# Causal self-attention of a decoder on Trainium2: query and key stacks of the late head pairs through a DRAM scratch instead of replication matmuls

## The chip, the cores and the metric

One Trainium2 chip, 8 cores. All cores run the same program; two cores share one of the four sequences of the batch (each computes the first layer for its whole sequence, and its own half of the rows later). The metric is the device time in microseconds of the slowest core. There is no exchange between the cores.

## The reference

A decoder of two layers with a layer norm behind each block: causal self-attention, cross-attention to 77 context rows and a mixture of experts in the first, the same again with wide heads in the second. The change touches only the first block, for 512 rows of width 128, with 16 heads of 8 columns:

```python
def _L0_attn_ref(x, Wq, Wk, Wv, Wo, bo, rel_emb):
    q = (x @ Wq).reshape(b, s, h, hd).transpose(0, 2, 1, 3)
    k = (x @ Wk).reshape(b, s, h, hd).transpose(0, 2, 1, 3)
    v = (x @ Wv).reshape(b, s, h, hd).transpose(0, 2, 1, 3)
    r = jnp.arange(s)
    dist = jnp.clip(jnp.abs(r[None, :] - r[:, None]), 0, CLIP)
    a_k = rel_emb[dist]
    scores = jnp.einsum('bhqd,bhkd->bhqk', q, k) * a_k
    causal = jnp.triu(jnp.ones((s, s), dtype=bool), k=1)
    scores = jnp.where(causal, -jnp.inf, scores)
    attn = jax.nn.softmax(scores / np.sqrt(hd), axis=-1)
    ctx = jnp.einsum('bhqk,bhkd->bhqd', attn, v)
    ctx = ctx.transpose(0, 2, 1, 3).reshape(b, s, h * hd)
    return ctx @ Wo + bo
x = _layernorm(x + _L0_attn_ref(x, ...), axis=-1)
```

## The kernel before, in words

The engines are programmed by hand, each with its own order of instructions, and meet at semaphores. The first attention is `narrow_causal_attention` (L398), one block of five engine programs.

*Parts and stacks.* Queries and keys (`FULL`) are each split into three bf16 parts whose sum has nearly the precision of fp32; they stand in `PARTS`, with 128 partitions (16 heads x 8 columns) and 512 columns. A score of fp32 precision is a sum of seven products of parts. For it, the kernel keeps for each pair of heads u a query stack `QS[:, u, :]` and a key stack `KS[:, u, :]`: 128 partitions, 64 for each head, of which 56 are the 7 products x 8 columns and the last 8 are zero. `QUERY_PRODUCTS` and `KEY_PRODUCTS` (L41, L42) say which part stands at which product. One matmul over 64 rows then gives the scores of a head. Before, every stack is made on PE by `replicate` (L304): three matmuls of the parts with a matrix of zeros and ones (`SELQ`, `SELK`) into a bank of PSUM, which ACT (`queries_out`, L550) copies to `QS` and DVE (`keys_out`, L599) to `KS`. From stack 2 on, both use the one bank `ps_f`, so queries and keys of a stack take turns.

*Head loop.* Scores run two heads ahead (`LEAD`). Step n of PE's loop over 16 heads: mask and scores of head n + 2 for the first two query tiles (L472, L476), transposes of the probabilities of head n (L491), the replication of the query stack n + 2 (as long as n is under 6), scores for the other two tiles, the replication of the key stack n + 2, the other transposes; in three steps of each four the products with the values of the group of four heads before (L503), from step 8 on in every fourth also the end of a group (L338). DVE multiplies the scores by the distance table and takes the maximum (L618, L624) and copies two transposed tiles; ACT takes the exponentials (L555) and copies the two larger transposed tiles (`take`, L564).

*SP's queue.* In this block SP only issues the 27 loads of `load_later` (L2412), weights of later blocks. The first that is used is for `finish`, which follows the attention: POOL adds the bias at L1497.

Of the kernel before, what the change touches and what calls it, by code (L numbers as in the profile page):

```python
# [6 lines left out]
BF16 = mybir.dt.bfloat16  # L7
# [27 lines left out]
NPART = 3  # L35


HROWS = P // 2
PRODUCTS = 7
MAXROW = PRODUCTS * HD8  # L40
QUERY_PRODUCTS = (slice(0, 3), slice(3, 6), slice(6, 7))  # L41
KEY_PRODUCTS = (slice(0, 7, 3), slice(1, 7, 3), slice(2, 7, 3))  # L42

NE = 8
HID0 = 512
# [263 lines left out]
    return mm  # L309


def keep_clock(c, bank, n):


    for _ in range(n):
        c.nc.tensor.matmul(bank, c.NOUGHT[:, 0:P], c.NOUGHT[:, :], start=True, stop=True)
# [78 lines left out]
        engine.wait_ge(self.loaded, 16 * 3)  # L395


def narrow_causal_attention(c, tag, weights, early):  # L398


    nc = c.nc
# [5 lines left out]
    with ExitStack() as own:  # L407
# [11 lines left out]
        M2 = c.sb(f"{tag}_M2", [P, QT], F32, own)  # L419
        RDEN = c.sb(f"{tag}_RDEN", [P, QT, GH], F32, own)  # L420
        (s_mask, s_ones, s_tab, s_proj, s_part, s_less, s_v, s_vout, s_q, s_k, s_qout, s_kout,
         scores, maxed, exped, turned, out_dve, out_act, products, s_ct, s_ftr, s_rden, s_ctx, s_rel) = (
            c.sem(f"{tag}_{n}") for n in
            ("mask", "ones", "tab", "proj", "part", "less", "v", "vout", "q", "k", "qout", "kout",
             "scores", "maxed", "exped", "turned", "out_dve", "out_act", "products", "ct", "ftr", "rden", "ctx", "rel"))
        full = [FULL[:, w, :] for w in range(2)]
        parts = [lambda i, w=w: PARTS[:, w, i, :] for w in range(2)]
        keys = lambda qt: (qt + 1) * P

        def stack_bank(first, u):  # L430
            return first[u] if u < len(first) else c.ps_f[:, :]

        with nc.Block() as block:
            @block.sync
            def _(sp):
                early(sp)

            @block.gpsimd
            def _(pool):
# [11 lines left out]
            @block.tensor  # L451
            def _(pe):
                def queries(u):
                    if u > 1:

                        pe.wait_ge(s_qout, 2)
                        pe.wait_ge(s_kout, u)
                    replicate(c, parts[0], c.SELQ, u, stack_bank(FIRST_Q, u)).then_inc(s_q, 1)

                def stack_keys(u):  # L460
                    if u >= 2:
                        pe.wait_ge(s_qout, u + 1)
                    replicate(c, parts[1], c.SELK, u, stack_bank(FIRST_K, u)).then_inc(s_k, 1)

                def score_pair(n, pair):

                    pe.wait_ge(s_qout, n // 2 + 1)
                    pe.wait_ge(s_kout, n // 2 + 1)
                    if n:
                        pe.wait_ge(maxed, 2 * (n - 1) + pair + 1)  # L470
                    for qt in (2 * pair, 2 * pair + 1):
                        nc.tensor.matmul(c.ps_s[:, qt, qt * P:keys(qt)], IDB[:, :], MASK[:, :],  # L472
                                         start=True, stop=True)
                    for qt in (2 * pair, 2 * pair + 1):
# [50 lines left out]
                for n in range(H):  # L525
                    t, j = divmod(n, GH)
                    for pair in range(2):
                        if n + LEAD < H:
                            score_pair(n + LEAD, pair)
                        if pair and n + 2 < PAIRS:  # L530
                            stack_keys(n + 2)
                        turn(n, 2 * pair)
                        turn(n, 2 * pair + 1)
                        if pair == 0 and n + 2 < PAIRS:
                            queries(n + 2)
                    if j == 0 and t >= 2:
# [10 lines left out]
            def _(act):  # L547
# [30 lines left out]
                for n in range(H):  # L578
                    t, j = divmod(n, GH)
                    for pair in range(2):  # L580
                        if pair:
                            take(n, 2)
                            take(n, 3)
                        if pair == 0 and n + 2 < PAIRS:
                            queries_out(n + 2)
                        if n + 1 < H:
                            probabilities(n + 1, 2 * pair)
                            probabilities(n + 1, 2 * pair + 1)
# [5 lines left out]
            def _(dve):  # L594
# [49 lines left out]
                for n in range(H):  # L644
# [2 lines left out]
                        maxima(n + LEAD, lambda: take_first(n))  # L647
                    else:
                        take_first(n)
                    if n + 2 < PAIRS:  # L650
                        keys_out(n + 2)
                    if j == 1 and t >= 2:
                        group_end_dve(c, dve, t - 2, s_ftr, s_rden, s_ctx, RDEN)
                for t in (GROUPS - 2, GROUPS - 1):
# [1748 lines left out]
def decoder(nc, a, out):  # L2403


    with ExitStack() as ctx:
# [11 lines left out]
              lambda act: weights_a.load(act, *(a[f"L0_attn_{n}"] for n in ("Wq", "Wk", "Wv"))),  # L2418
              lambda sp: weights_a.load_factors(sp, a["L0_attn_rel_emb"]), weights_a.factor_line, weights_a.lay_factors)

        narrow_causal_attention(c, "a", weights_a, load_later)
        finish(c, "a", "ctx", WO=small.a_wo, BO=small.a_bo, ready=small.wait)
        arena = c.sb("expert_weights", [P, 2 * NE * HID0], F32)
        A, CP, U = flat_operand_tiles(c, "e", ctx)
# [62 lines left out]
```

## Time and profile before

| | us |
|---|---|
| median of 2 runs (438.38 and 441.25) | 439.82 |
| the profiled execution | 438.23 |
| span of its slowest core | 436.5 |
| PE busy in the span | 374.0 (86%) |
| DVE busy | 255.4 (59%) |
| ACT busy | 225.8 (52%) |
| POOL busy | 71.6 (16%) |

The cores' spans lie between 433.6 and 436.5 us. The first attention ends at about 84 us of the span. The rows below name an engine (PE is the matmul, PEld its weight load, SPq the issue of DMAs by SP), the line, the operation, what is written and from what.

### The profile page before, as it was taken

To read this page: it belongs to the slowest core of one execution; us is meant where nothing else is said; L and a number is where in the kernel's file an instruction comes from. 1 tells how busy PE (TensorE), PEld (TensorE's weight loads), DVE (VectorE), ACT (ScalarE), POOL (GpSimd) and SP (SyncE) were. 2 spreads that over 40 slices of the span, in tenths; PEclk is the share of its full clock that TensorE was granted. 3 is DMA by queue.
4 is the path that set the end of the run, shared out by engine and by line. 5 is a ranking of instruction groups with operands and counts; after the bars stand their busy time and mean duration, and the time that the engine had idled before them with its cause. 6 is when DMAs were issued, how large, how long until landed. Compare 5 with 4: busy or idle time off the path is not lost. (4 is left out here: it accounts for less than half of the span.)

```text
span 436.5 us, 6657 instructions; the slowest of 8 cores (433.6 to 436.5 us)
## 1 busy us (share of the span) xinstructions
PE 374.0 (86%) x2300; PEld 213.9 (49%) x2312; DVE 255.4 (59%) x780; ACT 225.8 (52%) x472; POOL 71.6 (16%) x85
## 2 busy tenths in 40 slices
PE   4899999779977978878759999973999999897994
PEld 2454655325563441212124777662446556536794
DVE  5886875246865688986045232435676776255554
ACT  2487889238856244667725434311685676013521
POOL 6000000160034000000028990005000000023001
PEclk9999999899999997999995999995999999999999
DMA  3530000037900000000005000001810000000000
GB/s 60 91 28 1 2 2 2 0 128 179 268 8 1 0 2 1 3 2 3 1 0 193 1 2 0 2 0 36 240 51 2 0 2 0 2 0 2 0 2 12
DMA packets 26267, 14.48 MB, mean 33 GB/s; under 512 B 10925, under 2 KB 24314, under 8 KB 26234
## 3 DMA queue, kind: packets, MB, share of 16 engines
q1 hardware_dynamic: 25802, 13.86, 12.6%
q8 instruction: 19, 0.31, 0.3%
q10 hardware_dynamic: 432, 0.20, 0.2%
q14 instruction: 14, 0.11, 0.1%
HBM read 13.79 MB, written 0.13 MB: 32 GB/s over the span
## 5 line engine op out<-in xcount | busy, mean ns | idle before, releaser
L1374 DVE TENSOR_REDUCE c_NM<-ps_s 128x1 f32<-128x512 f32 x64 | 40.7, 683 | 6.3 <-PE ps_s L1192 6.1
L618 DVE CUSTOM_DVE_ANT_0 a_PR<-ps_s,a_TAB 128x128 f32<-128x128 f32 (+1 forms) x64 | 28.8, 487 | 11.6 <-PE ps_s L476 11.1
L555 ACT ACTIVATE a_PR<-a_PR,a_NM 128x128 f32<-128x128 f32 (+1 forms) x64 | 31.4, 553 | 2.1 <-DVE a_NM L624 2.1
L2287 PEld LDWEIGHTS ps_t<-expert_weights,f_HT 128*128 128x128 f32 x256 | 29.7, 192 | 3.3 <-issue 3.3
L2346 DVE SCALAR_TENSOR_TENSOR X<-ps_t,GATE,X 128x128 f32<-128x128 f32 x32 | 9.0, 344 | 37.0 <-PE ps_t L2287 37.0
L2322 ACT ACTIVATE f_HT<-ps_s,small_L_ffn_b 128x512 f32<-128x512 f32 x26 | 17.9, 687 | 23.6 <-PE ps_s L2261 23.6
L2287 PE MATMUL ps_t<-expert_weights,f_HT 128*128 128x128 f32 x256 | 29.7, 275 | 0.0
L2399 POOL TENSOR_SCALAR BH<-DIST 128x640 f32<-128x640 f32 x16 | 29.2, 1836 | 0.7
L1313 ACT ACTIVATE c_PT<-ps_t 128x512 f32<-128x512 f32 x42 | 23.8, 601 | 7.4 <-PE ps_t L1210 5.5
L2261 PE MATMUL ps_s<-XT,expert_weights 128*128 128x512 f32 x52 | 26.9, 652 | 0.0
L491 PE MATMUL ps_t<-ident,a_PR 128*128 128x128 f32 x160 | 25.4, 282 | 1.3 <-DVE a_PT L609 0.4
L1192 PE MATMUL ps_s<-c_KS,c_QS 64*128 64x512 bf16 x64 | 22.2, 408 | 4.7 <-DVE c_NM L1374 2.5
L1843 ACT ACTIVATE d_PT<-ps_t 128x512 f32<-128x512 f32 x32 | 18.7, 590 | 14.1 <-PE ps_t L1743 13.9
L1833 ACT ACTIVATE d_PR<-d_PR,d_NM 128x512 f32<-128x512 f32 x32 | 22.9, 716 | 3.7 <-DVE d_NM L1896 3.7
L491 PEld LDWEIGHTS ps_t<-ident,a_PR 128*128 128x128 f32 x160 | 17.4, 140 | 10.2 <-issue 4.9
L1896 DVE CUSTOM_DVE_ANT_0 d_PR<-ps_s,BH 128x512 f32<-128x512 f32 x32 | 20.7, 684 | 0.6 <-PE ps_s L1733 0.6
L564 ACT ACTIVATE a_PT<-ps_t 128x384 f32<-128x384 f32 (+1 forms) x32 | 16.4, 542 | 6.5 <-PE ps_t L491 6.4
L1220 PE MATMUL ps_v<-c_PT,c_VG 128*32 128x512 f32 x128 | 17.0, 604 | 1.6 <-ACT c_CT L1326 1.5
L1733 PE MATMUL ps_s<-d_K,d_Q 64*128 64x512 f32 x64 | 18.1, 641 | 0.0
L1759 PE MATMUL ps_v<-d_PT,d_VB 128*64 128x256 f32 x128 | 17.1, 391 | 0.3 <-ACT d_PT L1843 0.3
L1313 ACT ACTIVATE c_PT<-ps_s 128x512 f32<-128x512 f32 x22 | 13.2, 602 | 8.0 <-PE ps_s L1210 6.9
L1743 PE MATMUL ps_t<-ident,d_PR 128*128 128x128 f32 x128 | 16.9, 275 | 0.5 <-DVE d_PR L1907 0.5
(418 smaller groups left out, 756.5 us busy)
## 6 DMA issues: line engine op xcount, KB each, us to landing
expert_weights<-in_L_ffn_w SPq DMA_DIRECT2D x16, 256.0 KB, 6.2
expert_weights<-in_L_ffn_w SPq DMA_DIRECT2D x24, 128.0 KB, 3.3
small_L_ffn_b<-in_L_ffn_b SPq DMA_DIRECT2D x1, 512.0 KB, 6.2
e_Wk<-in_L_xattn_Wk SPq DMA_DIRECT2D x1, 512.0 KB, 5.0
e_Wv<-in_L_xattn_Wv SPq DMA_DIRECT2D x1, 512.0 KB, 6.2
e_Wq<-in_L_xattn_Wq SPq DMA_DIRECT2D x1, 512.0 KB, 7.0
e_Wo<-in_L_xattn_Wo SPq DMA_DIRECT2D x1, 512.0 KB, 8.4
d_Wq<-in_L_attn_Wq SPq DMA_DIRECT2D x1, 512.0 KB, 5.4
```

The costliest lines, as they stand in the source:

```text
L491: last = nc.tensor.transpose(c.ps_t[:, qt % 2, kt * P:(kt + 1) * P], PR[:, n % (LEAD + 1), qt, kt * P:(kt + 1) * P], c.ident[:, :])
L555: nc.scalar.activation(PR[:, n % (LEAD + 1), qt, 0:k], PR[:, n % (LEAD + 1), qt, 0:k], ACT.Exp, bias=NM[:, n % (LEAD + 1), qt:qt + 1]).the ...
L618: rel.inc(nc.vector.tensor_tensor_reduce(out=PR[:, n % (LEAD + 1), qt, 0:k], in0=c.ps_s[:, qt, 0:k], in1=TAB[:, QT * P - k:], scale=1.0, s ...
L1192: nc.tensor.matmul(MBANKS[m % 3], QS[head_rows(j), 2 * u + j // 2, qt * P:(qt + 1) * P], KS[head_rows(j), 2 * u + j // 2, :], start=True, ...
L1313: nc.scalar.activation(PT[:, w % PTS, j, :], KBANKS[m % 3], ACT.Exp).then_inc(s_exp, 1)
L1374: nc.vector.tensor_reduce(NM[:, u % 2, j, qt:qt + 1], MBANKS[m % 3], AX.X, ALU.max, negate=True).then_inc(s_max, 1)
L1833: nc.scalar.activation(PR[:, n % RING, e, :], PR[:, n % RING, e, :], ACT.Exp, scale=-1.0, bias=NM[:, n % RING, e:e + 1], accum_out=DEN[:, ...
L1843: nc.scalar.activation(PT[:, g % 2, e, :, qt * P:(qt + 1) * P], c.ps_t[:, e, :].rearrange("p (k q) -> p k q", q=P), ACT.Copy).then_inc(tak ...
L1896: nc.vector.tensor_tensor_reduce(out=PR[:, n % RING, e, :], in0=c.ps_s[:, 2 * (n % 2) + e, :], in1=c.BH[:, 2 * g + e, SO - P - qt * P:SO - ...
L2261: return nc.tensor.matmul(bank, weight, XT[:, :], start=True, stop=True)
L2287: mm = nc.tensor.matmul(c.ps_t[:, e % 2, q * P:(q + 1) * P], HT[:, e % 2, ch, q * P:(q + 1) * P], w.W2[:, e, ch, :], start=(ch == 0), stop ...
L2399: c.nc.gpsimd.tensor_scalar(c.BH[:, h, :], c.DIST[:, :], 2.0 ** (-8.0 / (H - h)), None, ALU.mult)
```

## The change

The replication matmuls of stacks 2 to 7 go, with the copies that empty them; stacks 0 and 1 are made as before. In their place SP stores the six parts (three of the queries, three of the keys) to a DRAM scratch `a_kept`, each as soon as it is there, loads the rows of zeros of stacks 2 to 7, waits until all six stores have landed, and loads the product rows in two rounds: for stacks 2 and 3, then for stacks 4 to 7. Each round is 28 DMAs: 2 (queries, keys) x 2 heads of a pair x 7 products, each of 8 partitions with two or four pieces of 1 KB. `load_later` comes behind these. PE waits for the first round at head 4, for the second at head 8.

```diff
+LATE_PAIRS = (range(2, 4), range(4, PAIRS))
...
+def lay_rows(sp, kept, w, dst, products, pairs, laid):
+
+
+    of = kept.rearrange("w i (u e d) s -> w i e d u s", e=2, d=HD8)
+    pairs = slice(pairs[0], pairs[-1] + 1)
+    for part in range(NPART):
+        for head in range(2):
+            for product in range(PRODUCTS)[products[part]]:
+                r = head * HROWS + product * HD8
+                sp.dma_start(dst[r:r + HD8, pairs, :], of[w, part, head, :, pairs, :]).then_inc(laid, 16)
+
+
+def lay_last_rows(sp, dst, src, laid):
+
+    for head in range(2):
+        sp.dma_start(dst[head * HROWS + MAXROW:(head + 1) * HROWS, 2:, :],
+                     src[0:HROWS - MAXROW, :].rearrange("p (a s) -> p a s", a=1).broadcast_to(
+                         [HROWS - MAXROW, PAIRS - 2, S])).then_inc(laid, 16)
+
+
+def lay_stacks(c, sp, kept, QS, KS, PARTS, KEY_TAIL, ready, stored, laid, tails):
+
+
+    for part in range(NPART):
+        for w in range(2):
+            ready(part, w)
+            sp.dma_start(kept[w, part], PARTS[:, w, part, :]).then_inc(stored, 16)
+    lay_last_rows(sp, QS, c.NOUGHT, tails)
+    lay_last_rows(sp, KS, KEY_TAIL, tails)
+    sp.wait_ge(stored, 16 * 2 * NPART)
+    for r, pairs in enumerate(LATE_PAIRS):
+        for w, (stack, products) in enumerate(((QS, QUERY_PRODUCTS), (KS, KEY_PRODUCTS))):
+            lay_rows(sp, kept, w, stack, products, pairs, laid[r])
...
+                lay_stacks(c, sp, kept, QS, KS, PARTS, c.NOUGHT, ready, s_stored, laid, s_tails)
                 early(sp)
+                for r in range(2):
+                    wait_stacks(sp, laid, s_tails, r)
...
-                    pe.wait_ge(s_qout, n // 2 + 1)
-                    pe.wait_ge(s_kout, n // 2 + 1)
+                    if n < 4:
+                        pe.wait_ge(s_qout, n // 2 + 1)
+                        pe.wait_ge(s_kout, n // 2 + 1)
+                    elif pair == 0 and n in (4, 8):
+                        wait_stacks(pe, laid, s_tails, n // 4 - 1)
...
-                        if pair and n + 2 < PAIRS:
-                            stack_keys(n + 2)
                         turn(n, 2 * pair)
                         turn(n, 2 * pair + 1)
-                        if pair == 0 and n + 2 < PAIRS:
-                            queries(n + 2)
...
-                        if pair == 0 and n + 2 < PAIRS:
-                            queries_out(n + 2)
...
-                    if n + 2 < PAIRS:
-                        keys_out(n + 2)
```

What stands in step 2 of PE's loop before (in brackets the semaphores that a row waits for; L472 and L476 are mask and scores of head 4, L491 the transposes of head 2, L307 the replication of stack 4):

```order
L472 MATMUL ps_s<-a_MASK,a_IDB 128x128 [waits a_maxed,a_kout,a_qout]
L472 MATMUL ps_s<-a_MASK,a_IDB 128x128
L476 MATMUL ps_s<-a_KS,a_QS 128x128
L476 MATMUL ps_s<-a_KS,a_QS 128x256
L491 MATMUL ps_t<-ident,a_PR 128x128 [waits a_out_act,a_exped] x2
L491 MATMUL ps_t<-ident,a_PR 128x128
L307 MATMUL ps_f<-a_PARTS,SELQ 128x512 [waits a_kout,a_qout]
L307 MATMUL ps_f<-a_PARTS,SELQ 128x512 x2
```

And in the changed kernel, at the same place:

```order
L525 MATMUL ps_s<-a_MASK,a_IDB 128x128 [waits a_maxed,a_tails,a_laid1]
L525 MATMUL ps_s<-a_MASK,a_IDB 128x128
L529 MATMUL ps_s<-a_KS,a_QS 128x128
L529 MATMUL ps_s<-a_KS,a_QS 128x256
L544 MATMUL ps_t<-ident,a_PR 128x128 [waits a_out_act,a_exped] x2
L544 MATMUL ps_t<-ident,a_PR 128x128
L525 MATMUL ps_s<-a_MASK,a_IDB 128x128 [waits a_maxed]
```

The replication has gone from between the transposes and the next scores, and the step's first matmul waits for the loads of the first round.

SP's program from the start of the block on, before:

```order
L434 UNCONDITIONAL_BRANCH [waits barrier_Pool_Activation_PE_DVE_SP_release]
L2413 DMA SEL<-in_own_half 128x2
L673 DMA b_WQ<-in_L_xattn_Wq 128x128
L673 DMA b_WK<-in_L_xattn_Wk 128x8
L673 DMA b_WV<-in_L_xattn_Wv 128x8
```

And in the changed kernel:

```order
L480 UNCONDITIONAL_BRANCH [waits barrier_Pool_Activation_PE_DVE_SP_release]
L339 DMA a_kept<-a_PARTS 128x512 [waits a_part] x4
L339 DMA a_kept<-a_PARTS 128x512 [waits a_less] x2
L328 DMA a_QS<-NOUGHT 8x6x512 x2
L328 DMA a_KS<-NOUGHT 8x6x512 x2
L322 DMA a_QS<-a_kept 8x2x512 [waits a_stored]
L322 DMA a_QS<-a_kept 8x2x512 x13
L322 DMA a_KS<-a_kept 8x2x512 x14
L322 DMA a_QS<-a_kept 8x4x512 x14
L322 DMA a_KS<-a_kept 8x4x512 x14
L2458 DMA SEL<-in_own_half 128x2
```

The 27 loads of `load_later` now stand behind 66 other DMAs and a wait for the stores.

## Rows read from the trace of the kernel before

**Rows 1.** Stretches: length, busy (instructions) PE, PEld, DVE, ACT, POOL, clock, DMA share, GB/s.
```profile
19.57:35.69 16.12, 15.21 (x95) 8.87 (x98) 13.44 (x57) 11.80 (x25) 0.00 (x0) 1.00 0.36 38
35.69:51.20 15.51, 14.95 (x118) 8.16 (x117) 11.21 (x49) 12.54 (x27) 0.00 (x0) 1.00 0.01 1
55.42:68.54 13.12, 12.98 (x113) 7.42 (x109) 10.45 (x50) 11.66 (x26) 0.00 (x0) 1.00 0.01 2
```
**Rows 2.** Order of time, PE, step 3: start, duration in us, instruction.
```profile
31.57 0.28 PE L472 MATMUL ps_s<-a_MASK,a_IDB 128*128 128x128 bf16 x2
...
32.76 0.81 PE L307 MATMUL ps_f<-a_PARTS,SELQ 128*128 128x512 bf16 x3
...
34.26 0.82 PE L307 MATMUL ps_f<-a_PARTS,SELK 128*128 128x512 bf16 x3
```
**Rows 3.** Order of time, PE: starts of steps 6, 7, 8, then the group end.
```profile
45.55 0.28 PE L472 MATMUL ps_s<-a_MASK,a_IDB 128*128 128x128 bf16 x2
...
48.82 0.28 PE L472 MATMUL ps_s<-a_MASK,a_IDB 128*128 128x128 bf16 x2
...
51.20 0.28 PE L472 MATMUL ps_s<-a_MASK,a_IDB 128*128 128x128 bf16 x2
...
53.89 0.60 PE L338 MATMUL ps_f<-ident,a_CT 128*128 128x128 f32 x4
54.42 1.07 PE L503 MATMUL ps_v<-a_PT,a_VG 128*32 128x512 f32 x8
```
**Rows 4.** Order of time, ACT: the copies that begin two steps in a row.
```profile
57.56 1.04 ACT L564 ACTIVATE a_PT<-ps_t 128x384 f32<-128x384 f32 x2 [0.61 <-PE ps_t L491]
...
60.82 1.03 ACT L564 ACTIVATE a_PT<-ps_t 128x384 f32<-128x384 f32 x2 [0.42 <-PE ps_t L491]
```
**Rows 5.** Order of time, DVE: the last parts of queries and keys.
```profile
11.96 1.47 DVE L284 TENSOR_TENSOR a_PARTS<-a_FULL,a_PARTS 128x512 bf16<-128x512 f32 x2
```
**Rows 6.** DMA issues: what, count, size of one, median us from issue to landing.
```profile
X<-in_x SPq DMA_DIRECT2D x1, 256.0 KB, 3.4
...
out<-XO SPq DMA_DIRECT2D x2, 64.0 KB, 1.5
...
c_Bqk<-in_L_ffn_b_qkv SPq DMA_DIRECT2D x2, 0.5 KB, 2.3
```
**Rows 7.** Order of time, SP's issues: start, duration in us.
```profile
0.81 0.44 SPq L150 DMA_DIRECT2D X<-in_x  x1
...
1.86 0.22 SPq L375 DMA_DIRECT2D a_REL<-in_L_attn_rel_emb  x1
...
9.18 0.34 SPq L673 DMA_DIRECT2D b_BK<-in_L_xattn_bk  x1
9.56 0.31 SPq L673 DMA_DIRECT2D b_BV<-in_L_xattn_bv  x1
...
12.20 0.43 SPq L893 DMA_DIRECT2D c_Bo<-in_L_ffn_b_o  x1
...
154.70 2.08 SPq L1064 DMA_DIRECT2D e_CP<-e_CH  x3
163.04 1.64 SPq L1154 DMA_DIRECT2D c_QS<-c_NMT  x2
```
**Rows 8.** Stretches, columns as in rows 1: a pause of PE, and heavy loads.
```profile
76.20:77.40 1.20, 0.02 (x2) 0.02 (x1) 0.00 (x0) 1.08 (x2) 0.00 (x0) 1.00 0.00 0
77.40:81.00 3.60, 3.60 (x20) 1.32 (x24) 0.55 (x2) 0.00 (x0) 0.00 (x0) 0.53 0.00 0
...
304.00:314.00 10.00, 9.55 (x34) 4.42 (x33) 5.39 (x14) 5.35 (x12) 1.66 (x3) 0.89 0.87 235
```
**Rows 9.** Order of time: first and last of the 27 later loads, and their first user.
```profile
6.88 0.36 SPq L2413 DMA_DIRECT2D SEL<-in_own_half  x1
...
20.54 0.43 SPq L2389 DMA_DIRECT2D small_L_ffn_b<-in_L_ffn_b  x1
...
84.37 1.41 POOL L1497 TENSOR_TENSOR X<-X,small_L_attn_bo 128x256 f32<-128x256 f32 x2 [74.40 <-SPq L1480]
```

More of the change, by code:

```diff
@@ L309, in replicate, with wait_stacks @@
     return mm
+def lay_rows(sp, kept, w, dst, products, pairs, laid):
[22 more added lines that the diff above has]
+            lay_rows(sp, kept, w, stack, products, pairs, laid[r])
+def wait_stacks(engine, laid, tails, r):
+    engine.wait_ge(laid[r], 16 * 2 * 2 * PRODUCTS)
+    engine.wait_ge(tails, 16 * 4)
 def keep_clock(c, bank, n):
@@ L395, in wait, with narrow_causal_attention @@
         engine.wait_ge(self.loaded, 16 * 3)
-def narrow_causal_attention(c, tag, weights, early):
+def narrow_causal_attention(c, tag, weights, early, kept):
     nc = c.nc
@@ L421, in narrow_causal_attention @@
         (s_mask, s_ones, s_tab, s_proj, s_part, s_less, s_v, s_vout, s_q, s_k, s_qout, s_kout,
-         scores, maxed, exped, turned, out_dve, out_act, products, s_ct, s_ftr, s_rden, s_ctx, s_rel) = (
+         scores, maxed, exped, turned, out_dve, out_act, products, s_ct, s_ftr, s_rden, s_ctx, s_rel,
+         s_stored, s_laid1, s_laid2, s_tails) = (
             c.sem(f"{tag}_{n}") for n in
             ("mask", "ones", "tab", "proj", "part", "less", "v", "vout", "q", "k", "qout", "kout",
-             "scores", "maxed", "exped", "turned", "out_dve", "out_act", "products", "ct", "ftr", "rden", "ctx", "rel"))
+             "scores", "maxed", "exped", "turned", "out_dve", "out_act", "products", "ct", "ftr", "rden", "ctx", "rel",
+             "stored", "laid1", "laid2", "tails"))
         full = [FULL[:, w, :] for w in range(2)]
@@ L428, in narrow_causal_attention @@
         keys = lambda qt: (qt + 1) * P
+        laid = (s_laid1, s_laid2)
         def stack_bank(first, u):
@@ L435, in _, with ready @@
             def _(sp):
+                def ready(part, w):
+                    if part < 2:
+                        sp.wait_ge(s_part, 2 * part + w + 1)
+                    else:
+                        sp.wait_ge(s_less, 2 + w + 1)
+                lay_stacks(c, sp, kept, QS, KS, PARTS, c.NOUGHT, ready, s_stored, laid, s_tails)
                 early(sp)
+                for r in range(2):
+                    wait_stacks(sp, laid, s_tails, r)
             @block.gpsimd
@@ L453, in queries @@
                 def queries(u):
-                    if u > 1:
-                        pe.wait_ge(s_qout, 2)
-                        pe.wait_ge(s_kout, u)
                     replicate(c, parts[0], c.SELQ, u, stack_bank(FIRST_Q, u)).then_inc(s_q, 1)
                 def stack_keys(u):
-                    if u >= 2:
-                        pe.wait_ge(s_qout, u + 1)
                     replicate(c, parts[1], c.SELK, u, stack_bank(FIRST_K, u)).then_inc(s_k, 1)
                 def score_pair(n, pair):
-                    pe.wait_ge(s_qout, n // 2 + 1)
-                    pe.wait_ge(s_kout, n // 2 + 1)
+                    if n < 4:
[3 more added lines that the diff above has]
+                        wait_stacks(pe, laid, s_tails, n // 4 - 1)
                     if n:
@@ L2419, in decoder @@
               lambda sp: weights_a.load_factors(sp, a["L0_attn_rel_emb"]), weights_a.factor_line, weights_a.lay_factors)
-        narrow_causal_attention(c, "a", weights_a, load_later)
+        narrow_causal_attention(c, "a", weights_a, load_later,
+                                nc.dram_tensor("a_kept", (2, NPART, P, S), BF16).ap())
         finish(c, "a", "ctx", WO=small.a_wo, BO=small.a_bo, ready=small.wait)
```

## Prediction, made before the changed kernel was run

> **What bounds the kernel now.** I first read where the change acts. The table of stretches shows the head loop of the first attention: from 19.57 to 35.69 us (loop steps 0 to 3) and from 35.69 to 51.20 us (steps 4 to 7) PE is busy 15.21 of 16.12 and 14.95 of 15.51 us, while ACT and DVE have 2.7 to 4.3 us free in each [rows 1]. So PE, with its short hand-overs, bounds these steps. The order of PE in one step tells what it does there: step 3 runs from 31.57 to 35.69, 4.12 us, and holds two groups of three replication matmuls, for one query stack and one key stack [rows 2]. Step 7 has neither these nor value products: 48.82 to 51.20, 2.38 us [rows 3]. The difference, 1.74 us, is six matmuls and their share of waiting for ps_f to be copied out.
>
> Next I read what is next in line. In the stretch 55.42 to 68.54, a full cycle of four steps that has no replication but all the value products and one group end, PE is busy 12.98 of 13.12 us and ACT 11.66 [rows 1]. In the ACT rows, one step begins with take at 57.56 and the next at 60.82, with 0.42 us idle ahead of it [rows 4]: 3.26 - 0.42 = 2.84 us of ACT work per head. DVE has 10.45 us in those four steps, 2.6 per head. So a step without value products, 2.38 us of PE, will be held by ACT at 2.84.
>
> **What is taken away.** Stacks 2 to 7 no longer come from PE: 36 matmuls on PE, six copies on ACT, six on DVE, in steps 0 to 5. If the new stacks were always there in time:
> - steps 0 to 3: four times ACT's 2.84, and 0.25 us (my allowance) for step 0, in which ACT starts late: 11.6 us against 16.12.
> - steps 4 to 7: the cycle of 13.12 without its group end, since that comes only from step 8 on: the transposes of the group end start at 53.89 and the value products behind them at 54.42 [rows 3], so 13.12 - 0.53 = 12.6 us against 15.51.
> Sum: 24.2 against 31.63, a gain of 7.4 us. It is the most that the change can give, because everything from step 8 on stays as it is.
>
> **What is added, all of it on SP.** Six stores of 128 KB, four loads of constant rows, one wait for all the stores, 28 loads of 8x2x512, 28 loads of 8x4x512, and only then the 27 loads that stood there before.
> - The stores follow the parts. The last part is written by DVE's two operations that begin at 11.96 and take 1.47 us together [rows 5]: 13.43. The store of the key half waits for that; the last two are issued one behind the other, and the last begins at about 13.6.
> - Landing of a store of 128 KB: no such row. The bounds are the 64 KB of out, 1.5 us, and the 256 KB of X, 3.4 us [rows 6]; I take 2.5, as the size lies between: landed at 16.1. The four constant loads, issued from 14.05 on, fill most of this time, so they cost nothing; they would cost some 0.5 us if the stores landed in 1.5.
> - Pitch p from one short load to the next: no row has 8 rows of two or four pieces. The nearest is b_BK, 8 rows out of DRAM: issued at 9.18, the next at 9.56, p = 0.38 us; a load of 128 rows in the same row of loads takes 0.43 for itself; X, with two levels, took 0.44. The upper bound is set by copies inside SBUF that regroup rows: 2.08 us for three, 1.64 for two, p = 0.7 to 0.8 [rows 7]. The loads have the same levels on both sides and come from DRAM, so they resemble the first ones; I take 0.40, a little over b_BK for the second level.
> - Do the DMA engines keep up? From 304 to 314 us they moved 235 GB/s while busy 0.87 of the time [rows 8], 16.9 GB/s for each busy engine. A load of eight rows may run on only eight of them: 32 KB then take 0.24 us, under 0.40. Issue binds, not transfer.
> - The last load of each series lands 2.3 us after its issue, as c_Bqk's small loads did [rows 6].
>
> So with first load at 16.15: stacks 2 and 3 are there at 16.15 + 27p + 2.3 = 18.5 + 27p = 29.3 us, stacks 4 to 7 at 18.5 + 55p = 40.5 us.
>
> **Who waits.** PE stands at the first score matmul of head 4, at the head of step 2. It gets there at 19.57 + 2 x 2.84 + 0.25 = 25.5 us and waits until 29.3: **3.8 us**. Behind it in PE's order stand the transposes of head 2, so ACT and DVE run dry as well, after the exponentials of heads 2 and half of 3. These are then done ahead, which gives back little, since ACT's next ones stand behind takes that wait for PE.
>
> The pause also has its price in clock. Near the end of this attention PE idled from 76.20 to 77.40 (0.02 us busy), and the stretch from 77.40 to 81.00 has a granted clock of 0.53 [rows 8], that is almost all at 1.2 GHz. A pause of 3.8 us is three times as long, so I expect the same. The 3.6 us at half clock lose up to 1.7 us of PE work; steps 2 and 3 have 2 x 0.46 us of slack towards ACT's 2.84, which leaves 0.8 us; I take 0.9.
>
> Step 6 then begins at 29.3 + 2 x 2.84 + 0.9 + 6.94 = 42.8 us, where 6.94 is steps 4 and 5: 12.59 less the 5.65 us from 45.55 to 51.20 [rows 3]. Stacks 4 to 7 are there at 40.5, so the second wait costs nothing, with 2.3 us to spare. Steps 6 and 7 end at 42.8 + 5.65 = 48.5 us against 51.20: **2.7 us sooner** (7.4 - 3.8 - 0.9).
>
> The 27 loads behind now start near 16.15 + 56 x 0.40 = 38.6 instead of 6.88; before, the last was issued at 20.54, so now near 52 us. Their first user is POOL's addition of the bias at 84.37 [rows 9], 81.7 after the change: some 29 us cover them.
>
> The profiled execution took 438.23 us with a span of 436.5; 438.23 - 2.7 = 435.5. The median of the two runs shown is 1.6 us above it, so I say 436.0.
>
> **A rule against the row.** For the store I have only bounds, 1.5 and 3.4 us. The Trainium skill, DMA: Bandwidth & Descriptors, section Anatomy of one DMA, puts a transfer at about 2.0 us plus its bytes over 436 GB/s, and says that most of it is the receipt of the last write, HBM being the slowest target. By it a store takes 2.3 us, an estimate from that page, and the sum would be 0.2 us better. The same page, Rules for kernel authors, advises to coalesce small transfers and to put 16 or more rows outermost. That speaks against 56 loads of eight rows; whether it matters here is told by the pitch.
>
> **The rivals.**
> - *The loads are issued slowly; slower than before.* One mechanism: SP's time for a small strided transfer. From p = 0.48 on, stacks 4 to 7 (18.5 + 55p) come later than PE reaches step 6 (18.5 + 27p + 13.5), and PE waits at head 8 as well. Step 7 then ends at 24.15 + 55p: no gain at p = 0.49, +8.8 us at p = 0.65, and at the 0.80 of the regrouping copies 68.2, or 17 us slower (455). For it: those copies are the only ones with few rows and several levels. Against it: they regroup and start in SBUF, while b_BK and b_BV are issued 0.38 us apart. Chance 0.17, of which 0.07 lies over 2%.
> - *Landing late, a mechanism of the scratch.* Stores that all eight cores write at once, and loads from the same memory on few engines, land later than in quiet rows. Each microsecond on the stores moves both series and the end by one: with 3.4 for the store and 3.4 for the last load the end is 2.0 us later, 437.5 of this execution's time, a change of nothing. The write receipt that the Trainium skill names (same page, same section) is the same mechanism. Chance 0.17, of which 0.02 over 2%.
> - *The loads are no hindrance.* With all stacks in time the gain is 7.4 us, 431. For this p must be under 0.26; only the one-row load of REL, 0.22 us for itself, is issued so fast [rows 7]. If the clock holds through the pause and p is 0.36, the gain is 4.7 (433.5). Chance of a gain over 5 us: 0.08.
> - *Forecast as worked out*, p from 0.36 to 0.48, one wait: gains of 0 to 5 us. Chance 0.58.
>
> **How the numbers follow.** The likeliest case spans 433 to 439. With the parts of the slow cases up to p = 0.60 and the late landings the range reaches 443.5; below, part of the third rival takes it to 432. A change of 2%, about what a measurement of this kernel can tell from none, is 8.8 us: under 431.0, which needs more than the greatest gain and a run below the median, 0.03; over 448.6, 0.09; within, 0.88.
>
> **What would show it.** SP rows: pitch of the short loads near 0.40; first short load near 16.1 us. PE: idle 3 to 5 us at the mask matmuls ahead of head 4, near 25.5 us, released by a DMA, none at head 8; granted clock near 0.5 behind it. Steps 4 to 7 in 12.6 us. The first attention ends 2 to 4 us sooner, and all later stages keep their length. It is wrong if PE never waits at head 4, if it waits at head 8, or if steps without replication take 3.5 us and more.

## The result, and the profile after the change

| | before | changed |
|---|---|---|
| median | 438.42 us (40 runs) | 441.27 us (41 runs) |
| ratio, 95% interval | | 1.0047, 1.0031 to 1.0064 |
| profiled execution | 438.23 us, span 436.5 | 440.94 us, span 439.0 |
| PE busy in that span | 374.0 us, 2300 matmuls | 371.3 us, 2276 matmuls |

The kernel is some 2 us slower, where 2.7 us less were forecast: the time is in the range, the sign is not. In some executions the cores of a die run at a lower clock, whatever the kernel, so that a median of 449 us and more below stands beside one of 458 to 463 us for the kernel before, measured with it.

First the spans and clocks of the cores of the changed kernel. Before, they lay between 433.6 and 436.5 us, without order.
```profile
core 0: 433.2 us, clock 0.952
core 1: 437.2 us, clock 0.938
core 2: 431.7 us, clock 0.957
core 3: 437.8 us, clock 0.946
core 4: 435.5 us, clock 0.952
core 5: 439.0 us, clock 0.949
core 6: 434.0 us, clock 0.950
core 7: 438.8 us, clock 0.949
```
The odd cores are all slower than before, the even ones faster (core 4 by no more than 0.1 us): core 0, on which the prediction's rows were read, went from 436.5 to 433.2. The time of the kernel is that of its slowest core, here core 5.

SP's issues in order of time, core 5 of the changed kernel (start, duration, instruction):
```profile
9.68 4.19 SPq L339 DMA_DIRECT2D a_kept<-a_PARTS  x6
13.91 1.61 SPq L328 DMA_DIRECT2D a_QS<-NOUGHT  x2
15.57 1.41 SPq L328 DMA_DIRECT2D a_KS<-NOUGHT  x2
17.03 6.97 SPq L322 DMA_DIRECT2D a_QS<-a_kept  x14
24.04 6.48 SPq L322 DMA_DIRECT2D a_KS<-a_kept  x14
30.56 6.53 SPq L322 DMA_DIRECT2D a_QS<-a_kept  x14
37.13 6.52 SPq L322 DMA_DIRECT2D a_KS<-a_kept  x14
43.69 0.41 SPq L2458 DMA_DIRECT2D SEL<-in_own_half  x1
```
And core 0:
```profile
22.80 4.74 SPq L322 DMA_DIRECT2D a_KS<-a_kept  x14
27.59 4.77 SPq L322 DMA_DIRECT2D a_QS<-a_kept  x14
32.40 4.78 SPq L322 DMA_DIRECT2D a_KS<-a_kept  x14
```
From one series to the next, (30.56 - 24.04)/14, the pitch is 0.466 us on core 5, and (27.59 - 22.80)/14 = 0.342 on core 0. The view of the scratch gives the issue itself (min, median, max in ns, and when), core 5:
```profile
L322 SPq DMA_DIRECT2D a_QS<-a_kept x28: 423/426/600, 17.0 to 36.7; - x28
```
core 0:
```profile
L322 SPq DMA_DIRECT2D a_QS<-a_kept x28: 298/301/791, 17.1 to 32.1; - x28
```
The trace of before had this difference already, on the load that the prediction took its pitch from. Core 0 has 0.34 and 0.31 us for b_BK and b_BV [rows 7]; core 5 of the same execution:
```profile
9.03 0.46 SPq L673 DMA_DIRECT2D b_BK<-in_L_xattn_bk  x1
9.54 0.41 SPq L673 DMA_DIRECT2D b_BV<-in_L_xattn_bv  x1
```
Cores 1, 3 and 7 read like core 5.

PE on core 5 of the changed kernel: starts of steps 1 to 4, 6 and 8 (compare [rows 2, 3]).
```profile
21.86 0.28 PE L525 MATMUL ps_s<-a_MASK,a_IDB 128*128 128x128 bf16 x2
...
31.95 0.40 PE L525 MATMUL ps_s<-a_MASK,a_IDB 128*128 128x128 bf16 x2 [7.23 <-DMA a_KS<-a_kept]
...
36.16 0.42 PE L525 MATMUL ps_s<-a_MASK,a_IDB 128*128 128x128 bf16 x2
...
40.38 0.42 PE L525 MATMUL ps_s<-a_MASK,a_IDB 128*128 128x128 bf16 x2
...
48.00 0.28 PE L525 MATMUL ps_s<-a_MASK,a_IDB 128*128 128x128 bf16 x2
...
53.65 0.28 PE L525 MATMUL ps_s<-a_MASK,a_IDB 128*128 128x128 bf16 x2
```
One wait, of 7.23 us, and none at step 6, where head 8 begins. The stretches between (columns as in [rows 1], the clock is the third number from the end):
```profile
19.04:24.73 5.69, 5.28 (x36) 3.13 (x36) 5.54 (x27) 3.80 (x9) 0.00 (x0) 1.00 0.16 41
24.73:31.95 7.22, 0.00 (x0) 0.00 (x1) 0.46 (x3) 2.43 (x6) 0.00 (x0) 0.79 0.15 37
31.95:36.16 4.21, 4.21 (x19) 2.65 (x20) 2.68 (x12) 0.49 (x1) 0.00 (x0) 0.50 0.22 69
36.16:40.38 4.22, 4.22 (x19) 2.67 (x18) 2.68 (x12) 2.89 (x6) 0.00 (x0) 0.50 0.26 75
40.38:44.74 4.36, 4.36 (x27) 2.09 (x26) 2.68 (x12) 3.73 (x8) 0.00 (x0) 0.75 0.26 67
44.74:51.27 6.53, 6.53 (x65) 3.66 (x61) 5.00 (x24) 5.48 (x13) 0.00 (x0) 1.00 0.30 52
53.65:66.77 13.12, 12.98 (x110) 7.42 (x108) 10.44 (x51) 11.66 (x26) 0.00 (x0) 1.00 0.47 70
```
The last stretch is the cycle of [rows 1], 13.12 us as before, with PE busy 12.98: nothing has changed from step 8 on. All of the loss lies ahead of it. Core 5 before: steps 0 to 7 from 19.41 to 51.03, 31.62 us. Now from 19.04 to 53.65, 34.61 us. Less the 0.37 us by which it starts sooner, that is 2.6 us, and this is also by how much the end of the attention moved on this core (84.12 to 86.74) and its span (436.3 to 439.0). The 27 later loads begin at 43.69 and end at 58.5; POOL first uses one at 86.82, so they are covered.

### The profile page after: what moved, and what is told of

It reads as the page before. It is cut to its first block and busy times, and to the rows that moved or that the text cites. A ratio compares the mean times of both kernels' runs of the same rounds, so it can differ in the third digit from the quotient of the medians.

```text
span 439.0 us, 6626 instructions; the slowest of 8 cores (431.7 to 439.0 us)
## 1 busy us (share of the span) xinstructions
PE 371.3 (85%) x2276; PEld 212.4 (48%) x2276; DVE 251.9 (57%) x774; ACT 222.4 (51%) x466; POOL 71.5 (16%) x85
## 5 line engine op out<-in xcount | busy, mean ns | idle before, releaser
L1419 DVE TENSOR_REDUCE c_NM<-ps_s 128x1 f32<-128x512 f32 x64 | 40.7, 683 | 6.1 <-PE ps_s L1237 5.9
L544 PE MATMUL ps_t<-ident,a_PR 128*128 128x128 f32 x160 | 27.7, 304 | 0.8 <-DVE a_PT L656 0.4
L1358 ACT ACTIVATE c_PT<-ps_t 128x512 f32<-128x512 f32 x42 | 23.8, 600 | 7.2 <-PE ps_t L1255 5.9
L544 PEld LDWEIGHTS ps_t<-ident,a_PR 128*128 128x128 f32 x160 | 18.7, 151 | 11.7 <-issue 5.8
L1788 PE MATMUL ps_t<-ident,d_PR 128*128 128x128 f32 x128 | 16.9, 275 | 0.5 <-DVE d_PR L1952 0.5
```

What stands on the lines that cost most here:

```text
L544: last = nc.tensor.transpose(c.ps_t[:, qt % 2, kt * P:(kt + 1) * P], PR[:, n % (LEAD + 1), qt, kt * P:(kt + 1) * P], c.ident[:, :])
L1358: nc.scalar.activation(PT[:, w % PTS, j, :], KBANKS[m % 3], ACT.Exp).then_inc(s_exp, 1)
L1419: nc.vector.tensor_reduce(NM[:, u % 2, j, qt:qt + 1], MBANKS[m % 3], AX.X, ALU.max, negate=True).then_inc(s_max, 1)
```

## The experiments

Ratios are to the kernel before, measured beside each run. Two theories were to be told apart. **Issue and clock**: the wait is SP's time for 28 short loads, the rest of the loss is TensorE's clock behind the pause. **Landing**: stores or loads in flight take the time. Numbers of steps are those of PE's loop.

**e4_from_pair4.** Stacks 2 and 3 by PE as before the change, 4 to 7 through the scratch in one round, which has until step 6.
```diff
-LATE_PAIRS = (range(2, 4), range(4, PAIRS))
+LATE_PAIRS = (range(4, PAIRS),)
...
-                    if n < 4:
+                    if n < 8:
...
+                        if pair == 0 and n + 2 < 4:
+                            queries(n + 2)
...
```


> Stacks 2 and 3 made by replication on PE as before, only stacks 4 to 7 through the scratch (28 loads of 8x4x512), waited for at head 8. Theory (everything is lost at the wait ahead of head 4): the loads are there by 32 us, head 8 is reached near 40 us, no wait and no slow clock; steps 2 and 3 fall to 2.84 us each and steps 4 to 7 to 12.6, a gain of 5.4 us, ratio 0.988. Rival (the scratch traffic or the relieved PE brings less than the step arithmetic says, or ACT takes back what PE gives): steps 2 and 3 stay above 3.5 us, ratio 0.995 to 1.0.

432.74 us against 441.06 for before, ratio 0.9844 (0.9789 to 0.9899). No wait, and the clock is 1.00 throughout. Steps 2 and 3 take 2.69 and 2.70 us, and step 8 begins on core 3 at
```profile
45.01 0.27 PE L530 MATMUL ps_s<-a_MASK,a_IDB 128*128 128x128 bf16 x2
```
which is 5.6 us sooner than 50.64 before. The mechanism of the change pays once nobody stands at the loads.

**e1_fill.** 33 zero matmuls in front of the wait at head 4, so that PE doesn't pause.
```diff
                     elif pair == 0 and n in (4, 8):
+                        if n == 4:
+                            keep_clock(c, c.ps_f[:, :], 33)
```


> The changed kernel with 33 matmuls of zeros (as keep_clock makes them, into ps_f) on PE just ahead of the wait for the first round; they take about 7.1 us, the length of the pause on the slowest core. Theory (the clock is the second half of the loss): the release stays at about 31.9 us on cores 1, 3, 5, 7, the granted clock stays 1.0, and steps 2 to 4 shrink from 12.8 us (31.95 to 44.74) to about 9.4, so the end comes 3.4 us sooner than in the changed kernel: about 1.3 us faster than before, ratio 0.997. Rival (ACT covers the slow clock, only the wait counts): ratio unchanged at 1.005.

442.82 us, ratio 1.0052 (1.0014 to 1.0090): as slow as the changed kernel, where 0.997 was expected. That the ratio is the rival's is chance, as the rows show. On core 3:
```profile
32.16 0.28 PE L527 MATMUL ps_s<-a_MASK,a_IDB 128*128 128x128 bf16 x2
...
46.66 0.28 PE L527 MATMUL ps_s<-a_MASK,a_IDB 128*128 128x128 bf16 x2 [2.32 <-DMA a_KS<-a_kept]
```
Steps 2 to 5 take 46.66 - 2.32 - 32.16 = 12.2 us, against 15.9 on the same core of the changed kernel (32.18 to 48.07). So the clock's price is 3.7 us. But PE then reaches head 8 at 44.3, before the second round has landed, and waits. The clock falls to half behind that wait (0.50 from 50 to 53 us), and step 8 begins at 55.27, against 53.71 in the changed kernel. The lost clock had hidden a second wait. On cores 1 and 5 the clock fell in steps 0 and 1 already, so that the 33 matmuls ended there at 34.1, and no wait followed at head 8.

**e17_fill_all.** As e1 (30 instead of 33), with one zero matmul after each half of steps 0 and 1.
```diff
+                        if n < 2:
+                            keep_clock(c, c.ps_f[:, :], 1)
```


> The changed kernel with all of its loads and right scores, with 30 zero matmuls ahead of the wait at head 4 and one after each half of steps 0 and 1: e14 with its second round back. e14 gave 0.9976. The clock is 1.00 to head 8; there the second round, issued by 44.5 us on cores 1, 3, 5, 7, holds PE to 46.7, where it would be at 46.9 to 47.2 less one step by e14 (head 8 is asked for at the head of step 6, near 43.9): a wait of 2.3 to 2.8 us and up to 1.5 us at half clock behind it. So 2.5 to 4 us slower than e14: 1.003 to 1.007. If the second round cost nothing, it would be 0.998.

The lowest two of its five times are 441.0 and 442.1 us; there is no ratio. The clock is 1.00 up to head 8, where the odd cores wait 1.4 to 2.6 us; core 1, and the clock behind it:
```profile
46.96 0.40 PE L527 MATMUL ps_s<-a_MASK,a_IDB 128*128 128x128 bf16 x2 [2.61 <-DMA a_KS<-a_kept]
```
```profile
46.90:50.00 3.10, 3.04 (x13) 1.56 (x14) 1.61 (x8) 0.00 (x0) 0.00 (x0) 0.50 0.29 47
```

**e14_fill_all_short.** e17 with four loads of zeros in place of the second round: this kernel leaves out the scores of heads 8 to 15, and the work on them stays.
```diff
-    for r, pairs in enumerate(LATE_PAIRS):
...
+    for w, (stack, products) in enumerate(((QS, QUERY_PRODUCTS), (KS, KEY_PRODUCTS))):
+        lay_rows(sp, kept, w, stack, products, LATE_PAIRS[0], laid[0])
+    for stack in (QS, KS):
...
+        sp.dma_start(stack[HROWS:, 4:, :], c.NOUGHT[HROWS:, :].rearrange("p (a s) -> p a s", a=1).broadcast_to([HROWS, 4, S])).then_inc(laid[1], 16)
```


> As e12 (30 zero matmuls ahead of the wait at head 4; second round replaced by four loads of zeros, which leaves the scores of heads 8 to 15 wrong and the work on them the same), with one zero matmul more after each half of steps 0 and 1. In e12 the clock fell to half in steps 0 and 1 on cores 0, 4 and 5 before any wait; PE then came late to the 33 fillers, and step 8 began at 50.66 to 52.18 us there, against 49.5 to 50.5 on cores 3, 7 and 1. If that fall is what kept e12 at 1.005, it goes here: clock 1.00 on all cores from 17 us on, step 8 at 49.5 to 50.5 on all, ratio 0.996 to 1.000. If something outside the head loop makes e12 slow (the later loads, contention with the other cores), the ratio stays at 1.004 or more with the same step starts.

436.95 us, before 438.50, ratio 0.9976 (0.9955 to 0.9998). Clock 1.00 on all cores; step 8 begins between 49.1 and 49.8 us. The first round alone eats all but some 1 us of the gain.

**e9_fill_short_second and e12_fill_short_again.** Made ahead of e14, the same kernel twice: e14 with 33 fillers at head 4 and none in steps 0 and 1.

> The changed kernel with the pause at head 4 filled by 33 matmuls of zeros and the second round cut to four loads of zeros: stacks 4 to 7 hold zeros, so this kernel leaves out the scores of heads 8 to 15. Theory (in e1_fill the clock was saved, but the second round then came too late, at 46.7 us on core 3 against step 6 at 44.3): no wait at head 8; step 8 starts near 49.9 us against 53.7 in the changed kernel, the 3.8 us that the slow clock costs; ratio 0.998. Rival (the filler itself costs what the clock gives): ratio 1.005 as in e1_fill.

> The kernel of e9 once more, for a ratio: e1's 33 zero matmuls ahead of the wait at head 4 keep PE busy, and the second round of 28 short loads is replaced by four loads of zeros, which leaves the scores of heads 8 to 15 wrong and the work on them the same. What remains of the change's costs is the first round alone, with no loss of clock. By the sum: e1 took 4 us off steps 2 to 5 against the changed kernel and gave 2.3 us of it back at head 8. Without that wait, step 8 comes 3.1 us sooner than in the changed kernel, near 50.5 us, and the kernel is 1 us faster than before, or equal to it: 0.996 to 1.001. If the loss of the changed kernel lay elsewhere (contention, later loads), this stays at 1.004 or over.

e9: 458.9 us beside 458.2 for the kernel before, no ratio; on core 5 step 8 begins at 50.55, with no wait at head 8, 3.1 us sooner than in the changed kernel. e12: 462.75 us, ratio 1.0053 (1.0027 to 1.0078), a miss (0.996 to 1.001 was expected). Its cores 0, 2, 4 and 5 are at half clock from about 20 us, before any wait, come late to the fillers, and core 0 reaches step 8 at 52.18. That miss led to e14, which takes this fall away.

**e3_one_round.** One round of 28 loads of 8x6x512 instead of two of 8x2 and 8x4.
```diff
-LATE_PAIRS = (range(2, 4), range(4, PAIRS))
+LATE_PAIRS = (range(2, PAIRS),)
```


> One round of 28 loads of 8x6x512 for stacks 2 to 7 instead of two rounds: the same bytes in half as many DMAs, all waited for at head 4. Theory (the time of a short load is its issue, not its transfer): the pitch stays at 0.34 us on even and 0.465 us on odd cores, the release at head 4 stays within 0.5 us, ratio 1.005. Rival (the eight engines that move them are the bound): 48 KB take longer than 16 KB, the pitch rises in proportion to the bytes, the release comes several us later, ratio 1.01 or more.

444.21 us, ratio 1.0077 (1.0036 to 1.0117), between the two that were expected. The pitch stays (6.55 us for 14 on odd cores), but the landing doesn't. Core 2, SP, then PE, then the stretch from the last short load on:
```profile
22.48 5.47 SPq L322 DMA_DIRECT2D a_KS<-a_kept  x14
28.00 0.36 SPq L2457 DMA_DIRECT2D SEL<-in_own_half  x1
```
```profile
34.14 0.39 PE L524 MATMUL ps_s<-a_MASK,a_IDB 128*128 128x128 bf16 x2 [9.00 <-DMA a_KS<-a_kept]
```
```profile
28.00:34.00 6.00, 0.00 (x0) 0.00 (x0) 0.00 (x0) 0.00 (x0) 0.00 (x0) 0.63 0.74 122
```
All are issued by 28.0 and the release comes 6.1 us later: on the even cores transfer binds here. The odd cores issue the last load near 31 us and are released 2.2 to 2.9 us later, at 32.8 to 34.2. 122 GB/s at a share of 0.74 of 16 engines are 10.3 GB/s for a busy engine, not the 16.9 of [rows 8].

**e2_zeros_first.** The four loads of constant rows ahead of the stores.
```diff
+    lay_last_rows(sp, QS, c.NOUGHT, tails)
+    lay_last_rows(sp, KS, KEY_TAIL, tails)
     for part in range(NPART):
...
-    lay_last_rows(sp, QS, c.NOUGHT, tails)
-    lay_last_rows(sp, KS, KEY_TAIL, tails)
```


> The changed kernel with the four loads of zero rows ahead of the stores instead of behind them; SP has nothing to do there from 6.8 to 9.7 us. Theory (the zero rows outlast the landing of the stores): the first short load is issued near 16.1 us instead of 17.03, the release comes 0.9 us sooner, ratio about 1.003. Rival (they are covered, as the prediction had it): no change, 1.005.

440.88 us, ratio 1.0019 (0.9996 to 1.0042). The four take SP 3.1 us behind the stores and 3.9 in front of them, where they delay the stores (10.67 instead of 9.68), so the first short load comes at 16.97 instead of 17.03. PE is released at 31.3 to 31.7 on odd cores instead of 32.0 to 32.2, since the first series takes less: 6.51 us and not 6.97 on core 5. The difference to 1.0047 is 0.3%, and the intervals overlap.

**e6_rows8 and e7_rows16.** The scratch is written in the order of the stacks' rows (six stores that repeat each part, two of zeros), and read in pieces of 8 rows, 64 loads, or of 16 rows, 32 loads. The loop of e7, where e6 has 8 in place of 16:
```diff
...
+    for r in range(0, P, 16):
+        sp.dma_start(dst[r:r + 16, pairs, :], of[r:r + 16, pairs, :]).then_inc(laid, 16)
...
```


> The scratch of e5_ordered, loaded in pieces of 8 rows: 32 loads in the first round and 32 in the second. If a short load costs by its eight rows, the pitch is again 0.34 us on even and 0.465 on odd cores, and the second round lands after 51 us on odd ones, a wait at both heads, ratio 1.015 or more.

> The ordered scratch of e6, loaded in pieces of 16 rows instead of 8: 16 loads per round, 32 in all. In e6 a load of eight rows took SP 0.34 us on cores 0, 2, 4, 6 and 0.465 on cores 1, 3, 5, 7; loads of 128 rows take 0.43 on all. If the surcharge of the odd cores belongs to each load whatever its rows, the pitch here is again 0.34 and 0.465, a round takes 5.4 or 7.4 us, and odd cores are released at head 4 some 8 us earlier than in e6 (34.4), near 26.5. If it belongs to loads of fewer than 16 rows, both kinds of core issue alike, at 0.36 to 0.43 each. Either way PE waits at most 2 us at head 4 and none at head 8, and the kernel is 4 to 7 us faster than before: 0.984 to 0.991.

Issue of one load (view of the scratch), 8 rows, core 4, then core 5:
```profile
L319 SPq DMA_DIRECT2D a_KS<-a_kept x32: 268/300/692, 23.4 to 40.6; - x32
```
```profile
L319 SPq DMA_DIRECT2D a_KS<-a_kept x32: 268/424/707, 25.5 to 48.1; - x32
```
16 rows, core 0, then core 5:
```profile
L319 SPq DMA_DIRECT2D a_KS<-a_kept x16: 423/426/1457, 21.5 to 33.5; - x16
```
```profile
L319 SPq DMA_DIRECT2D a_KS<-a_kept x16: 421/423/1305, 21.8 to 33.4; - x16
```
With 16 rows both kinds of core need 0.42 us, with 8 rows only the even ones are quicker. So a load costs an odd core 0.42 in the median, with 8 rows as with 16, and it is the number of loads that sets the time: with the 32 loads of e7 the odd cores begin step 2 at 27.0 to 27.8 us, with the 64 of e6 at 34.2 to 34.5, and wait again at head 8. As wholes, neither has a ratio: e6's lowest of 3 times is 446.81 us, with spans from 435.6 to 444.6 us (before: 433.6 to 436.5); e7's median is 457.5 beside 460.0, that is 0.995, and the expected 0.984 to 0.991 isn't borne out. PE waits up to 2.5 us at head 4 there.

**e5_ordered, e10_ordered, e13_ordered.** One kernel, three times: the ordered scratch and one load per stack and round, four in all.
```diff
...
+    sp.dma_start(dst[:, pairs, :], of[:, pairs, :]).then_inc(laid, 16)
...
```


> The same scratch in another order of rows, so that a whole stack is one load: row 8d+r of a head instead of 8r+d. Each part is stored once with its products side by side (1 to 3 copies per row, a repeated source), a zero row is stored too, and a round is 2 loads of 128 rows instead of 28 of 8: 12 DMAs in all instead of 66. Theory (the 28 short issues are the loss): both rounds are issued by 20 us and landed by 25, PE waits nowhere, steps 0 to 3 take 2.7 us each and steps 4 to 7 12.6; start of step 8 near 42.8 us, 7.8 us sooner than before, ratio 0.982. Rival (without replication PE is so lightly loaded in steps 0 and 1 that its clock falls, as it did on core 1 of the changed kernel before any wait): half clock on some cores between 20 and 30 us, 1 to 3 us of the gain lost, ratio 0.985 to 0.99.

> The kernel of e5 once more, for a ratio: stores that repeat each part into the rows of a scratch laid out as the stacks are, then one load per stack and round, four in all. In the changed kernel SP issues 56 short loads in 26.6 us on core 5, PE waits 7.2 us at head 4 and works some 10 us at half clock behind it. If the number of loads costs the time, nothing waits at head 4, the head loop reaches step 8 near 42.6 to 43.9 us against 50.6 on core 3 before and 53.65 on core 5 after the change, and the kernel takes 7 to 8 us less than before, a ratio of 0.981 to 0.984. If late landing of stores or loads were what counts, PE would still wait at head 4, and the ratio would be 0.99 or more.

> The ordered scratch (e5, e10) on another chip, in the hope that the kernel before is undisturbed there. e10 took 453.65 us where the kernel before took 459.98, a quotient of 0.986 without an interval. By the theory that the number of loads and the clock behind the pause are the cost of the changed kernel: no wait at head 4, step 8 reached 7 to 8 us sooner than before, and the ratio 0.981 to 0.986. Where the granted clock falls to half within steps 0 to 3, 1.2 to 2 us of it are lost again, and the ratio is nearer to 0.986.

e13: 432.62 us, before 438.50, ratio 0.9868 (0.9850 to 0.9886); e5 452.7 and e10 453.65 beside 458.2 and 460.0, without a ratio. The four loads are issued from 17.73 to 19.7, nothing waits at head 4. But spans spread from 426.1 to 432.4, and the slowest core, 5, works at half clock from 20 to 37 us, with no pause over 0.6 us ahead of it:
```profile
17.00:20.00 3.00, 2.14 (x16) 0.98 (x15) 2.93 (x15) 2.20 (x5) 0.00 (x0) 0.99 0.38 98
20.00:23.00 3.00, 3.00 (x14) 1.82 (x14) 2.26 (x10) 0.63 (x2) 0.00 (x0) 0.50 1.03 257
23.00:34.00 11.00, 11.00 (x47) 6.59 (x47) 6.83 (x32) 8.04 (x17) 0.00 (x0) 0.50 0.57 127
```
It begins step 8 at
```profile
48.40 0.28 PE L523 MATMUL ps_s<-a_MASK,a_IDB 128*128 128x128 bf16 x2
```
where cores 0, 1 and 6, whose clock stays at 1.00, do so at 42.8 to 43.1. (The 40.7 and 46.0 us of the expectations for e15 and e18 are starts of step 7.)

**e8_ordered_fill, e11_ordered_fill, e15_ordered_fill.** As e13, with one zero matmul after each half of steps 0 to 3.
```diff
                         turn(n, 2 * pair + 1)
+                        if n < 4:
+                            keep_clock(c, c.ps_f[:, :], 1)
```


> As e5_ordered, with one matmul of zeros after each half of steps 0 to 3, where replication stood. They cost PE 0.43 us per step, which ACT's 2.7 covers all but 0.1. Theory of the light load: granted clock 1.0 on all cores, ratio 0.982 or better, and below e5_ordered if clocks fall there. Rival (load in steps 0 and 1 does not matter): as e5_ordered or 0.4 us slower.

> As e10, with one more zero matmul after each half of steps 0 to 3 (eight in all), for the clock. On cores where the granted clock falls to half near 20 us without a pause ahead of it, about 1.2 us were lost in e5. The fillers themselves cost about 1 us (step 8 at 43.7 on all cores in e8). If the slowest core is one that loses its clock in e10, this is equal to e10 or up to 0.5 us faster; if not, 1 us slower than e10, a ratio of 0.983 to 0.987.

> Ordered scratch with one zero matmul after each half of steps 0 to 3 (as e8 and e11), on a quiet chip. In e13 the ordered scratch alone gave 0.9868, and its slowest core, core 5, worked at half clock from about 20 to 36 us with no wait ahead of it; step 8 began there at 46.0, on core 0 at 40.7 to 43.1. If that fall costs the kernel time, it is gone here at the price of 1 us of fillers: step 8 near 43.7 on every core, ratio 0.981 to 0.985. If the clock is no cost, this is slower than e13 by the fillers: 0.988 or 0.989.

The clock holds at 1.00 on all cores to step 8, which begins between 43.0 and 44.2 us. By the times nothing is gained over e13, where 0.982 or better was expected: e11 had 0.9870 (0.9846 to 0.9893), and the lowest times of e8 and e15, which have no ratio, are 431.8, 433.6 and 433.8 us.

**e16_ordered_fill2, e18_ordered_fill2.** The same kernel twice: fillers in steps 0 and 1 alone (`n < 2`).

> As e15 with fillers in steps 0 and 1 alone (four). If the fall near 20 us is all there is to prevent, the clock is 1.00 on all cores as in e15, step 8 comes 0.4 to 0.6 us sooner, and the ratio is 0.980 to 0.984. If steps 2 and 3 need fillers too, some core falls to half there, and the ratio is that of e15 or higher by up to 0.004.

> The kernel of e16 (ordered scratch, one zero matmul after each half of steps 0 and 1) once more, since e16's ratio has an interval of over 2%. In e16 the granted clock was 1.00 on all cores and step 8 began at 42.6 to 43.2 us, against 40.7 to 46.0 in e13, whose slowest core decides. By this the kernel should be 1 to 2.5 us faster than e13 (0.9868): a ratio of 0.981 to 0.985. If the clock's fall in e13 costs the whole nothing, the ratio is 0.987 or 0.988.

e16: 0.9854 (0.9740 to 0.9967). e18: 0.9811 (0.9716 to 0.9907), with 430.3, 431.0 and 431.9 us as its lowest times; those of e13 are 431.9 to 434.1. In its profiled execution every core lies between 426.9 and 428.4 us, and core 5 reads
```profile
20.00:23.00 3.00, 2.96 (x22) 1.72 (x20) 2.93 (x14) 1.10 (x3) 0.00 (x0) 1.00 0.89 248
23.00:34.00 11.00, 10.72 (x80) 6.62 (x78) 10.34 (x49) 10.92 (x25) 0.00 (x0) 1.00 0.57 131
```
with step 8 at 43.41 instead of 48.40. It beats the kernel before and the changed one. That it beats e13 is shown on the slowest core of the traces (428.4 against 432.4 us); the intervals of the ratios overlap.

## Why the prediction went wrong, step by step

Core 5, steps 0 to 7, the forecast beside what was measured:

| | forecast | measured |
|---|---|---|
| steps 0 and 1 | 5.9 | 5.69 |
| wait at head 4 | 3.8 | 7.22 |
| steps 2 and 3, with the clock | 6.6 | 8.43 |
| steps 4 to 7 | 12.6 | 13.27 |
| sum | 28.9 | 34.61 |

Of the 5.7 us between the sums, the wait has 3.4 and the clock behind it 2.5; steps 0 and 1 give 0.2 back.

- **The pitch failed.** "I take 0.40, a little over b_BK" was read on core 0; the odd cores had 0.46 us for that same load, and need 0.466 here. 27 loads make that 1.8 us. The bounds of the term held it, the choice did not, since the end is set by the slowest core.
- **"They cost nothing" failed**: the four constant loads take SP 3.1 us (13.91 to 17.0) where 2.0 was allowed for. The first short load comes at 17.03 instead of 16.15, another 0.9. The rest of the release, 31.95 instead of 29.3, is 0.5 for a slower first series, less 0.4, since the last load landed after 1.9 instead of 2.3 us. PE also arrives at 24.73, not 25.5. On the even cores the release is at 28.6 to 29.0 and the wait 3.6 to 4.2, as forecast, but by misses that cancel: on core 0 the pitch of 0.342 takes off 1.6 us and the landing 0.7, while the later first load and a slower first series add 0.9 each.
- **The size of the clock's loss failed.** The fall was forecast, but with 3.6 us at half clock and a price of 0.9. It stays at half from inside the pause to 42.5 us, over 10 us in which PE has no gap. Steps 2 and 3 take 4.2 us each, of which ACT's slack of 0.46 covers little, and steps 4 to 7 lose 0.7 as well. e1 prices it at 3.7. With 4.2 us one of the prediction's own signs of being wrong is met, steps without replication of 3.5 us and more.
- **Engines' rate failed, without effect here.** "16.9 GB/s" for a busy engine is 10.3 in e3. In the changed kernel the last load lands 1.9 us after its issue, so its pieces of 16 and 32 KB keep up; e3's of 48 KB do not on the even cores.
- **The second wait** did not come, as forecast, but for another reason. What there is to spare exists only with the lost clock: e1 and e17 have the wait. The threshold of the first rival, p = 0.48, was too high for that reason: where steps 2 to 5 take 12.2 us and not 13.5, as in e1, 28 loads at 0.466 are already too slow.
- **Landing late** is refuted as a cause: stores landed in 2.2 us (median on core 5; 2.5 taken), the last load of the round in 1.9. The fit of the Trainium skill, DMA: Bandwidth & Descriptors, section Anatomy of one DMA, by which a store would take 2.3 us (an estimate), is given there for DMAs issued by gpsimd; these were issued by SP, and the trace is near it all the same. Of that page's Rules for kernel authors, the advice to coalesce is borne out by e13's four loads against 56. No run tests 16 or more rows outermost by itself, as e7 also halves the number of loads.
- **Right**: one wait, at head 4, released by a DMA; steps without replication and without a wait of 2.7 us (e4; 2.84 forecast); the greatest gain (7.4 forecast; on core 5 of e18, with no wait and no lost clock, steps 0 to 7 take 23.8 us where 24.2 were forecast, and the ratio makes it 438.5 x 0.0189 = 8.3); the later loads hidden; all that comes after as before.

So the first of the rivals is the nearest to what happened: slow issue, slower than before. In ratios: without a wait 0.987 (e13), and with the clock held 0.981 (e18, whose interval of 1% either way holds 0.987 too). The first round of short loads, with the clock held, makes it 0.998 (e14), 5 to 7 us more. The second round, or in its place the lost clock, adds another 3 to 5 us: 1.005 (e1, and the changed kernel; 441 to 442 us in e17). Second wait and lost clock lie over each other, which is why taking one away gained nothing.

**Open**: why an odd core needs 0.42 us where its neighbour needs 0.30; no run changed anything of a core's place. And what makes the clock fall near 20 us on some cores once the replication is gone: four extra matmuls prevent it on every core that was traced, and more than that the runs don't tell.

## What to carry to other kernels

Price a queue of small DMAs by count times pitch on the slowest kind of core, and read the price on all cores, since a load that is 0.12 us dearer there is 3.5 us dearer after 28. Lay data out once, where it is stored, so that a consumer's buffer is filled by one load and not by 28. Where a change takes matmuls away, count the clock as a term of its own: look for pauses of several us, and test with a few cheap fillers how much of the loss is the clock's and how much the wait's.

## What the runs showed of the hardware that was not expected

- An 8-row load out of DRAM takes SP 0.300 us on even cores and 0.424 on odd ones (medians of 28 to 32); with 16 rows 0.42 on both.
- After a pause of 7.2 us TensorE worked at 1.2 GHz for over 10 us, busy without a gap (core 5). The length of the pause did not decide it: after 3.8 us the clock was at half until 39.5 us on core 4, after 3.6 us until 33.2 on core 0. On cores 2, 3, 4, 5 and 7 of e13 it fell to that level between 19.9 and 21.3 us with no gap over 0.6 us ahead of it.
- 8-row loads of 6 KB a row (e3) moved 10.3 GB/s for each busy engine, against 16.9 for the large weight loads.
- Loads of four constant blocks from SBUF to SBUF, 8 rows by six repeats, cost SP 0.7 to 0.8 us each, twice a plain load.
